# Top-two routing of the first token groups interleaved with the last matrix products of the feed-forward ahead of it

### What is the reference?

```python
# end of the attention layer
h = gelu(_ln(x_out, ln3_g, ln3_b) @ li2_w + li2_b, approximate=False)
x = x + x_out + h @ li3_w + li3_b
# experts, on xt = layernorm(x)
logits = silu(xt @ rw1 + rb1) @ rw2 + rb2
_, idx = top_k(logits, 2)
w = softmax(where(mask, logits, -inf), axis=1)
h = silu(einsum('nd,edh->enh', xt, we1) + be1)
eo = einsum('enh,ehd->end', h, we2) + be2
x = x + xt + einsum('ne,end->nd', w, eo)
```

### What does the change do?

In the feed-forward ahead of the experts, the normalising, turning and routing of groups 0 and 1 move from behind the loop into its last iterations; groups 2 and 3 stay behind it. On VectorE, the shifts of groups 2 and 3 now stand behind the sort of the first half, and the routing of group 0 behind the sum of group 2. The diff, one part for each engine:

```diff
 TensorE, feed_forward
+            if N.then is not None and g == NG - 1:
+                tokens_turned(N.then, 0)
+            if N.then is not None and g == NG:
+                router_hidden(N.then, 1)
             if g >= 1:
                 contract(g - 1)
-        for half in range(HALVES if N.then is not None else 0):
-            for r in (2 * half, 2 * half + 1):
+            if N.then is not None and g == NG - 1:
+                router_hidden(N.then, 0)
+                logits(N.then, 0)
+                tokens_turned(N.then, 1)
+        if N.then is not None:
+            logits(N.then, 1)
+            sort_half(N.then, 0)
+            for r in (2, 3):
                 tokens_turned(N.then, r)
-            for r in (2 * half, 2 * half + 1):
+            for r in (2, 3):
                 router_hidden(N.then, r)
-            for r in (2 * half, 2 * half + 1):
+            for r in (2, 3):
                 logits(N.then, r)
-            sort_half(N.then, half)
+            sort_half(N.then, 1)
 ScalarE, feed_forward
                 if not N.pwl and g + 2 < NG:
                     normed(name, N.source, g + 2)
+                if N.then is not None and g == NG - 2:
+                    tokens_normed(N.then, 0)
+                if N.then is not None and g == NG - 1:
+                    sem.wait_ge(K.affine_split, N.affine0 + NG)
+                    tokens_turned(N.then, 0)
+                    tokens_normed(N.then, 1)
+                    router_hidden(N.then, 0)
+                    tokens_turned(N.then, 1)
+                    router_hidden(N.then, 1)
...
         if N.then is not None:
-            for r in (0, 1):
+            for r in (2, 3):
                 tokens_normed(N.then, r)
-            sem.wait_ge(K.affine_split, N.affine0 + NG)
-            for half in range(HALVES):
-                for r in (2 * half, 2 * half + 1):
-                    tokens_turned(N.then, r)
-                for r in (2 * half, 2 * half + 1):
-                    router_hidden(N.then, r)
-                if half == 0:
-                    for r in (2, 3):
-                        tokens_normed(N.then, r)
+            for r in (2, 3):
+                tokens_turned(N.then, r)
+            for r in (2, 3):
+                router_hidden(N.then, r)
             gates()
 VectorE, feed_forward
         for g in range(NG + 1):
+            if N.then is not None and g == NG - 1:
+                shift_of(1, routed_norm[N.then.name, 1])
...
-            if N.then is not None and g == 3:
-                for r in (0, 1):
-                    shift_of(r, routed_norm[N.then.name, r])
+            if N.then is not None and g == NG - 2:
+                shift_of(0, routed_norm[N.then.name, 0])
...
-            if N.then is not None and g == 2:
-                for r in (0, 1):
-                    tokens_stats(N.then, r)
+            if N.then is not None and g in (1, 2):
+                tokens_stats(N.then, g - 1)
+            if N.then is not None and g == NG - 1:
+                route(N.then, 0)
         if N.then is not None:
             for r in (2, 3):
                 tokens_stats(N.then, r)
-            route(N.then, 0)
+            route(N.then, 1)
+            sort_half(N.then, 0)
             for r in (2, 3):
                 shift_of(r, routed_norm[N.then.name, r])
-            route(N.then, 1)
-            sort_half(N.then, 0)
             for r in (2, 3):
                 route(N.then, r)
             sort_half(N.then, 1)
 GpSimd, feed_forward
-            if N.then is not None and g == 2:
-                for r in (0, 1):
-                    rstd(slice(0, 128), group(r))
+            if N.then is not None and g in (1, 2):
+                rstd(slice(0, 128), group(g - 1))
```

### Where does the old version spend its time?

How to read it: one execution, slowest core, us unless ns; L and a number is a source line. 1 busy time by engine, 2 the same in 40 slices (tenths; PEclk the granted TensorE clock), 3 DMA queues, 4 the chain that set the end, 5 groups by cost and what they waited for, 6 DMA issues and landing times.

```text
span 1229.0 us, 37179 instructions
## 1 busy us (share of the span) xinstructions
PE 902.8 (73%) x14939; PEld 689.6 (56%) x14996; DVE 849.1 (69%) x2295; ACT 734.9 (60%) x1500; POOL 553.4 (45%) x580
## 2 busy tenths in 40 slices
PE   2777655869999866578888678988479855786663
PEld 1455555736767844345666446776268733555663
DVE  4666635888888789587886677767656848666443
ACT  5776543777665566576647566657457674764321
POOL 3464744445546445345453322122551575656034
PEclk9788867999999977789999789999679967877787
DMA  3321132120001010110001000000032221110123
GB/s 106 95 85 35 47 102 68 51 67 29 28 28 29 11 41 20 39 41 12 3 4 46 1 2 3 5 4 2 28 116 80 67 74 39 43 35 25 45 82 93
DMA packets 59722, 53.20 MB, mean 43 GB/s; under 512 B 10592, under 2 KB 47968, under 8 KB 59362
## 3 DMA queue, kind: packets, MB, share of 16 engines
q1 hardware_dynamic: 53777, 41.62, 11.7%
q0 software_dynamic: 4096, 8.40, 2.3%
q10 hardware_dynamic: 1683, 0.81, 0.2%
HBM read 33.90 MB, written 16.25 MB: 41 GB/s over the span
## 4 chain that ended last, share of the span: by engine, by line
PE 36%; DVE 28%; ACT 14%; issue 10%; POOL 6%; DMA 4%; POOLq 1%; ACTq 0%; SPq 0%; DVEq 0%
PE psum L713 13%; PE psum L1265 5%; DVE area L1971 4%; POOL sorted_in L2917 3%; PE psum L1283 3%; PE psum L840 2%; DVE stats L1952 2%; ACT xn L1379 2%; ACT area L1355 2%; DVE negm L2113 1%; DVE x L2509 1%; DVE area L2145 1%; PE psum L720 1%; PE psum L1285 1%; DMA area<-sorted_in 1%
## 5 line engine op out<-in xcount | busy, mean ns | idle before, releaser
L1355 ACT ACTIVATE area<-psum 128x512 bf16<-128x512 f32 (+4 forms) x214 | 107.1, 525 | 121.8 <-PE psum L713 62.8
L1971 DVE TENSOR_TENSOR area<-psum,area 128x512 bf16<-128x512 f32 (+4 forms) x206 | 117.1, 600 | 41.1 <-ACT area L1355 39.5
L2720 POOL TENSOR_TENSOR moe<-stage,moe 128x512 bf16<-128x512 f32 x47 | 54.9, 1168 | 120.0 <-ACT moe L1350 120.0
L2620 DVE TENSOR_TENSOR area<-area 128x512 bf16<-128x512 f32 x106 | 72.4, 688 | 51.8 <-ACT area L1869 35.5
L1537 ACT ACTIVATE area<-psum 77x1024 f32<-77x1024 f32 (+1 forms) x96 | 92.7, 1017 | 24.2 <-PE psum L840 24.2
L1265 PE MATMUL psum<-xT_hi,moe 128*128 128x128 bf16 x848 | 99.8, 230 | 6.5 <-DVE xT_lo L1971 4.5
L1265 PE MATMUL psum<-xT_lo,moe 128*128 128x128 bf16 x424 | 86.3, 231 | 0.0
L1283 PE MATMUL psum<-moe,area 128*128 x424 | 85.3, 282 | 0.5 <-DVE area L2620 0.4
L1265 PEld LDWEIGHTS psum<-xT_hi,moe 128*128 x848 | 77.5, 104 | 10.7 <-issue 8.2
L2847 POOL TENSOR_TENSOR area<-area 128x640 bf16<-128x640 f32 x64 | 79.2, 1261 | 0.5 <-ACT area L1696 0.5
L2713 POOL TENSOR_SCALAR rstd<-moments 128x4 f32<-128x4 f32 (+1 forms) x49 | 13.2, 269 | 146.4 <-DVE moments L1956 146.4
(11 more groups left out here) (271 smaller groups left out, 3033.7 us busy)
## 6 DMA issues: line engine op xcount, KB each, us to landing
area<-sorted_in SPq DMA_DIRECT2D x22, 256.0 KB, 3.6
sorted_out<-area SPq DMA_DIRECT2D x22, 256.0 KB, 2.3
stage<-in_w_L0m SPq DMA_DIRECT2D x16, 256.0 KB, 2.8
stage<-in_w_L2m SPq DMA_DIRECT2D x16, 256.0 KB, 2.8
stage<-in_w_L3m SPq DMA_DIRECT2D x16, 256.0 KB, 2.8
sorted_in<-area SPq DMA_DIRECT2D x2, 1472.0 KB, 7.2
stage<-in_w_L2a SPq DMA_DIRECT2D x8, 320.0 KB, 3.2
stage<-in_w_L1x SPq DMA_DIRECT2D x6, 320.0 KB, 3.1
```

What stands on the lines that cost most here:

```text
L1355: ins = act.activation(out, bank, ACT.Copy)
L1971: ins = dve.tensor_tensor(out, bank, high, ALU.subtract)
L2620: dve.tensor_tensor(R.HL[u], R.HF[u], upper(R.HF[u]), ALU.subtract).then_inc(K.tile_split, tiles.one())
```

### How long did it take before?

| | |
|---|---|
| median of 3 runs | 1231.67 us (1228.4 to 1314.65) |
| profiled execution, own time | 1230.77 us |
| its span in the profile | 1229.0 us |
| TensorE matmul busy | 902.8 us (73%) |
| VectorE busy | 849.1 us (69%) |
| ScalarE busy | 734.9 us (60%) |
| GpSimd busy | 553.4 us (45%) |

### What did the forecast say?

The prediction took a serial chain to the sort and scatters as the bound, not engine throughput. The sort would start some 2.4 us later, the second half's delay just fitting its room: likeliest +2 us, 1233 us, range 1227 to 1239.

### Did it help?

About level: a run takes 0.33% more time than it did.

Over 42 runs of each kernel the time went from 1231.31 to 1236.88 us (medians); the ratio is 1.0033, with a 95% interval of 1.0022 to 1.0044. That is a loss of about 4.1 us: slower, clear of noise, and well within 2%. The ratio compares the means of the fast runs, 1231.69 and 1235.75 us, and leaves out two far slower executions of each kernel (1314.65 and 1516.98 us before, 1884.94 and 2075.71 us after); the two medians lie 5.6 us apart.

What follows compares the result with a forecast made beforehand.

Steps and rivals of the forecast that it cites:

- The direction: Whole kernel: a slower kernel was called likeliest, +2 us, as the last product would stand behind the router in TensorE's program order.
- About 6.3 us: TensorE between the products of groups 2 and 3: router products, table load, Silu, logits, turning and copy in series, about 6.3 us.
- The result of group 3 is added near 866.3 instead of 859.77: End of the feed-forward: the last product's result comes later because router pieces of about 6.3 us stand ahead of it.
- What follows the result, 5.25 us by the prediction: VectorE behind group 3's result: add 0.7, statistics of groups 2 and 3 about 2.4, routing of group 1 2.15 us.
- The 2.15 for one group's routing: VectorE's routing of group 1 ahead of the sort: 2.15 us, half of what lies between first logits and 869.15.
- It just about fits: Ahead of the expert stage: second half's shifts wait about 9 us longer, against 6.5 us of room plus 2.4.
- The rival of 1240 us: Expert stage's opening: delayed gates, not scatters, open it, giving about 1240 us; called the strongest way to a slower kernel.
- the gain of up to 2 us: TensorE's wait for ScalarE: if group 0's router finished inside it, the kernel would gain 2 us at most.
- the +2 us: Whole kernel: the likeliest case, 2 us slower, 1233 us.
- the forecast was 2.4 us: Start of the first half's sort: near 871.6, some 2.4 us later than before, and the scatters with it.

### Why was the prediction right, with one term too small?

The main cause of the 4.1 us: TensorE took up the feed-forward's last product only at 866.24 us, 6.6 us after its inputs were ready at 859.61, because the router of groups 0 and 1 stood ahead of it in TensorE's program and waited twice for ScalarE; behind the first of those waits TensorE's clock halved, so that the product itself took 4.8 us in place of 3.1. With idle products in the waits it stayed whole and the product took 3.1. With the product moved ahead of group 1's router and the first wait filled with idle products, the delay of the sort (its first matrix product, counted from the start of group 3's hidden products) fell from 4.48 to 0.66 us and the kernel stood at 1.0008 of the kernel before (0.9987 to 1.0030; 1.0022 to 1.0044 for the change as it was made).

Where the time went, from the traces of before and after. The result of group 3 came 8.83 us later: the product ahead of it (group 2's) started 0.83 later; a stall of 0.45 between the two products vanished; the router's pieces between them took 6.79; the last product took 1.66 more. Together 0.83 - 0.45 + 6.79 + 1.66 = 8.83. Behind the result, only 5.03 us were left to the sort in place of 9.38, since the routing was largely done: 4.35 gained. The rest, 4.48, is the loss.

- The direction was right, and for the reason given: the early routing shortens what follows the last product, but delays that product by more.
- "About 6.3 us" between the two products: measured 6.79, though not by the terms that were added up. From the router product of group 0 to its logits it took 2.34 us, not 3.03, since the table load of 1.28 ran mostly beside the product; logits 0.89 (forecast 1.0); turning and copy 1.72 (1.3); the router product of group 1 held TensorE 1.84 us (1.0).
- "The result of group 3 is added near 866.3 instead of 859.77", 6.5 us later: measured 8.83. This is the mis-sized term. (The terms add up to 6.33, which gives 866.1; the text doesn't say where the other 0.2 come from.) It took the products at the durations of before, when the clock was full. What was left out: the clock at 1.2 GHz (1.66 us on the product and 0.8 on the router product), and what now stands ahead of group 2's product and starts it 0.83 us later: the turning of group 0 on TensorE (0.58), and 0.25 of waiting for a bank of PSUM (the memory that TensorE writes) that the first hidden activation frees, which ScalarE's normalising of group 0 puts off by 1.27 us. With idle products in TensorE's waits the clock stayed at 2.4 GHz and 2.87 us of the sort's delay were gone.
- ScalarE's queue is part of it too. It had no pause ahead of group 0's Silu, which began 0.43 us behind the router product that it reads; TensorE waited 1.27 us there, and 0.78 where ScalarE had nothing else to do (last product ahead of the whole router).
- The order isn't the whole of it. With the last product ahead of the whole router its result came at 9.52 us after the start of group 3's hidden products (8.83 before the change), but the sort still at 20.38 (18.21 before, 22.69 after): the router of group 1 then ran alone behind that of group 0, at the halved clock. Before the change the two groups' routers overlapped; that overlap is lost too.
- What follows the result, 5.25 us by the prediction (0.7 + 2.4 + 2.15): measured 5.03. The 2.15 for one group's routing was called half of what lies between the first logits and the sort; by its rows (863.87 and 869.15) that half is 2.64. The routing of group 1 took 2.06, so the number used fits, though the rows named don't give it.
- "It just about fits", of the second half's delay of about 9 us in 6.5 + 2.4 us of room: right in the outcome. The gates came 10.87 us later, and ScalarE's first operation of the expert stage, by which the room was reckoned, did wait for them: it came 5.10 us later, 0.62 more than the sort. But the stage's first turning waits for the scattered rows: with the shifts of groups 2 and 3 put back ahead of the first sort the gates ended 4.1 us sooner and the first turning came at the same moment (50.85 against 50.86 us after the start of the hidden products). There was 0.05 us of room: with the last product ahead of the whole router, or of group 1's router, GpSimd and the first turning waited for VectorE's gates.
- The rival of 1240 us, that the gates open the stage, didn't come. Nor did the gain of up to 2 us, which needed the router of group 0 to fit into TensorE's wait: before the change TensorE stood still for 0.45 us between the last two products, and what was put there took 6.79.
- The time, 1233 us with a range of 1227 to 1239, holds the measured 1236.88; the +2 us should have been +4. In the sort the forecast was 2.4 us, measured 4.48.

The Trainium skill, in "PSUM — Partial Sum Buffer", section "Engine vs sequencer instructions", says that matrix products start and finish in program order. The trace agrees: the product ready at 859.61 stood until 866.24 behind the router's. It also says, in "TensorE: Matmul & The Clock Gate", section "HAM oscillation — how this bites in real kernels", that a TensorE whose wait for DMA is longer than the work between two waits is throttled and starts its next work at the low clock. The trace agrees in kind only: here the wait was one of 1.27 us for ScalarE, far shorter than the work ahead of it, the logits right behind it still ran at full clock (1.03 us for eight), and the clock fell about 1 us after the wait; twelve products then took 1.49 us, and 0.83 with the waits filled.

What stays open: the last 0.66 us, those of the kernel with the product moved and the first wait filled. The turning of group 0 ahead of group 2's product and ScalarE's early normalising are candidates, from their place in the trace; no run took either away alone. The effects that are told apart here rest on intervals inside single profiled executions; the ratios' intervals, 3 to 6 us wide, agree with them but don't separate all of them.

### What carries over to other kernels?

Moving work into another engine's gaps can fill TensorE's queue with short operations that each wait for a round trip to ScalarE; whatever stands behind them in program order pays for all the waits. Putting the last product ahead of part or all of that work took half of the loss away (the sort's delay fell from 4.48 to 2.15 and 2.17 us), not more, since the moved work then ends last; no order that was tried beat the kernel before. When waits are added ahead of a burst of products, cost the burst at half clock too: here filling the waits took 2.87 of the 4.48 us away.

### What did the runs show of the hardware?

- The granted clock halved behind a pause of TensorE of only 1.27 us: busy shares of 0.53 and 0.20 in two microseconds, then a full one, at whose end the clock fell. Eight products whose results nobody reads, in that pause and the next, kept it at 2.4 GHz through the last product and shortened the way to the sort by 2.87 us.
- The halved clock reaches the short f32 products as well: eight f32 logits products took 1.88 us at it against 1.06, and one group's router product 2.05 against 1.08.
- A ScalarE table load of 1.28 us before the Silu ran beside the product whose result the Silu reads (859.67 to 860.95, the product until 860.53), so it cost the chain at most 0.43 us.
- GpSimd took up its next stage 2.9 us behind the end of its last scatter, before the change and after it; ScalarE began 0.8 us behind VectorE's last operation where that came last.
